# Cross attentions: weights, vectors and context loaded in the stage in front, output weights in the stage itself

## The edit

The weight matrices but `Wo`, the vectors and the context of each cross attention become tiles of a `CrossAttentionWeights`, allocated in a phase around both the stage in front and the cross attention. Their transfers are issued from SP in the stage in front: behind the second tile's load of `delD`, and behind the load of tile 4 of `recC`. The semaphore `loaded` is theirs. `Wo` is loaded at the start of the cross attention, on a semaphore of its own, for which VectorE waits ahead of `centre_output_weights`, and SP at the end. For the gated one the surrounding phase `xg_early` is new, with one more exit (clearing of semaphores and barrier); the phase `later` was there before but had no semaphores, so its exit now clears and meets a barrier as well.

```diff
--- before.py
+++ after.py
@@ -712,7 +712,7 @@
     return o_dram, g_dram
 
 
-def recurrence_close(nc, X, ones_mean, ident, w, o_dram, g_dram, later):
+def recurrence_close(nc, X, ones_mean, ident, w, o_dram, g_dram, later, following):
     HD = 16
     with Phase(nc, "recC") as pc:
         pair = lambda name, shape: [pc.sb(f"{name}{b}", shape) for b in range(2)]
@@ -767,6 +767,8 @@
             for n in range(2, TILES):
                 sp.wait_ge(og_done, n - 1)
                 load(n)
+                if n == 4:
+                    following.load(sp, w)
             sp.wait_ge(later_loaded, LATER_LOADS)
 
         @block.gpsimd
@@ -1013,7 +1015,27 @@
                     last_scale(n - 2)
 
 
-def cross_attention_stage(nc, X, ones_mean, ident, w, gated):
+class CrossAttentionWeights:
+
+    def __init__(self, ph, gated):
+        self.prefix = "L0_xattn" if gated else "L1_xattn"
+        self.names = ["Wq", "Wk", "Wv"] + (["Wg"] if gated else [])
+        self.vecs = ["qln_g", "qln_b", "kvln_g", "kvln_b", "bg"] if gated else ["bq", "bk", "bv", "bo"]
+        self.W = {n: ph.sb(n, [P, C2, D]) for n in self.names}
+        self.V = {n: ph.sb(n, [P, C2]) for n in self.vecs}
+        self.CTX = ph.sb("ctx", [P, C2, BATCH * 64])
+        self.loaded = ph.sem("loaded")
+        self.LOADED = 16 * (len(self.names) + len(self.vecs) + 1)
+
+    def load(self, sp, w):
+        sp.dma_start(self.CTX[:], w["ctx_1024"].rearrange("(c p) t -> p c t", p=P)).then_inc(self.loaded, 16)
+        for n in self.names:
+            sp.dma_start(self.W[n][:], w[f"{self.prefix}_{n}"].rearrange("(c p) o -> p c o", p=P)).then_inc(self.loaded, 16)
+        for n in self.vecs:
+            sp.dma_start(self.V[n][:], w[f"{self.prefix}_{n}"]).then_inc(self.loaded, 16)
+
+
+def cross_attention_stage(nc, X, ones_mean, ident, w, gated, early):
     HEADS, DH, KEYS = 16, D // 16, 64
     HC = HEADS // C2
     PAIRS = HEADS // 2
@@ -1022,16 +1044,14 @@
     HALF, HH = P // 2, HC // 2
     CT = BATCH * KEYS
     CHUNKS = NT // P
-    pre = "L0_xattn" if gated else "L1_xattn"
     with Phase(nc, "xg" if gated else "xp") as ph:
-        names = ["Wq", "Wk", "Wv", "Wo"] + (["Wg"] if gated else [])
-        W = {n: ph.sb(n, [P, C2, D]) for n in names}
-        vecs = (["qln_g", "qln_b", "kvln_g", "kvln_b", "bg"] if gated else ["bq", "bk", "bv", "bo"])
-        V = {n: ph.sb(n, [P, C2]) for n in vecs}
+        W, V = dict(early.W), early.V
+        W["Wo"] = ph.sb("Wo", [P, C2, D])
+        wo_loaded = ph.sem("wo_loaded")
         bias = {n: ph.sb(f"bias_{n}", [P, C2]) for n in (["q", "k", "v", "g"] if gated else [])}
         if not gated:
             bias = {"q": V["bq"], "k": V["bk"], "v": V["bv"]}
-        CTX = ph.sb("ctx", [P, C2, CT])
+        CTX = early.CTX
         CXC = ph.sb("ctx_centred", [P, C2, CT])
         CSQ = ph.sb("ctx_squared", [P, C2, CT])
         crstd = ph.sb("ctx_rstd", [P, CT])
@@ -1063,7 +1083,7 @@
         ps_s = [ph.ps(f"ps_s{b}", [P, HEADS * KEYS]) for b in range(2)]
         ps_t = ph.ps("ps_t", [P, PAIRS, P])
         bank = [ph.ps(f"bank{b}", [P, NT]) for b in range(2)]
-        loaded = ph.sem("loaded")
+        loaded = early.loaded
         masks_done = ph.sem("masks_done")
         prep = ph.sem("prep")
         full = [ph.sem(f"bank_full{b}") for b in range(2)]
@@ -1122,12 +1142,9 @@
 
         @block.sync
         def _(sp):
-            for n in names:
-                sp.dma_start(W[n][:], w[f"{pre}_{n}"].rearrange("(c p) o -> p c o", p=P)).then_inc(loaded, 16)
-            for n in vecs:
-                sp.dma_start(V[n][:], w[f"{pre}_{n}"]).then_inc(loaded, 16)
-            sp.dma_start(CTX[:], w["ctx_1024"].rearrange("(c p) t -> p c t", p=P)).then_inc(loaded, 16)
-        LOADED = 16 * (len(names) + len(vecs) + 1)
+            sp.dma_start(W["Wo"][:], w[f"{early.prefix}_Wo"].rearrange("(c p) o -> p c o", p=P)).then_inc(wo_loaded, 16)
+            sp.wait_ge(wo_loaded, 16)
+        LOADED = early.LOADED
         kv_src = CXC if gated else CTX
 
         @block.gpsimd
@@ -1428,6 +1445,7 @@
 
             def centre_output_weights():
                 Wo = W["Wo"]
+                dve.wait_ge(wo_loaded, 16)
                 nc.vector.tensor_reduce(wo_sum[:], Wo[:], AX.X, ALU.add).then_inc(wo_centred, 1)
                 dve.wait_ge(wo_centred, 1)
                 nc.vector.tensor_scalar(wo_sum[:], wo_sum[:], -1.0 / D, None, ALU.mult).then_inc(wo_centred, 1)
@@ -2056,7 +2074,7 @@
 
 
 
-def delta_stage(nc, X, ones_mean, ident, w):
+def delta_stage(nc, X, ones_mean, ident, w, following):
     HEADS, HD = 4, D // 4
     TAPS = 4
     HALO = TAPS - 1
@@ -2941,6 +2959,8 @@
                     if n >= 2:
                         sp.wait_ge(resid, n - 1)
                     sp.dma_start(x_in[n % 2][:], w["x"].rearrange("(c p) t -> p c t", p=P)[:, :, NT * n:NT * n + NT]).then_inc(x_loaded[n % 2], 16)
+                    if n == 1:
+                        following.load(sp, w)
 
             @block.tensor
             def _(pe):
@@ -3226,14 +3246,17 @@
                 nc.gpsimd.affine_select(out=ident[:], in_=ident[:], compare_op=ALU.not_equal, fill=1.0, base=0,
                                         pattern=[[-1, P]], channel_multiplier=1)
 
-        delta_stage(nc, X, ones_mean, ident, w)
-        cross_attention_stage(nc, X, ones_mean, ident, w, gated=True)
+        with Phase(nc, "xg_early") as ph:
+            gated = CrossAttentionWeights(ph, True)
+            delta_stage(nc, X, ones_mean, ident, w, gated)
+            cross_attention_stage(nc, X, ones_mean, ident, w, True, gated)
         expert_stage(nc, X, ones_mean, ident, w, sorted_in, sorted_out, zeros_written)
         o_dram, g_dram = recurrence_stage(nc, X, ones_mean, ident, w)
         with Phase(nc, "later") as ph:
             later = FeedForwardWeights(ph)
-            recurrence_close(nc, X, ones_mean, ident, w, o_dram, g_dram, later)
-            cross_attention_stage(nc, X, ones_mean, ident, w, gated=False)
+            plain = CrossAttentionWeights(ph, False)
+            recurrence_close(nc, X, ones_mean, ident, w, o_dram, g_dram, later, plain)
+            cross_attention_stage(nc, X, ones_mean, ident, w, False, plain)
             lora_ffn_stage(nc, X, ones_mean, out, later)
```

## What the kernel has to compute

```python
def _layernorm(x, axis=-1, eps=1e-05):
    m = jnp.mean(x, axis=axis, keepdims=True)
    v = jnp.var(x, axis=axis, keepdims=True)
    return (x - m) / jnp.sqrt(v + eps)
...
    def _L0_xattn_ref(q, k, v, qln_g, qln_b, kvln_g, kvln_b, Wq, Wk, Wv, Wg, bg, Wo):
...
    def _L1_xattn_ref(q, k, v, Wq, bq, Wk, bk, Wv, bv, Wo, bo):
...
        qh = (q @ Wq.T + bq).reshape(B, Nq, H, D).transpose(0, 2, 1, 3)
        kh = (k @ Wk.T + bk).reshape(B, Nkv, H, D).transpose(0, 2, 1, 3)
        vh = (v @ Wv.T + bv).reshape(B, Nkv, H, D).transpose(0, 2, 1, 3)
        scale = D ** (-0.5)
        attn = jax.nn.softmax(jnp.einsum('bhqd,bhkd->bhqk', qh, kh) * scale, axis=-1)
        out = jnp.einsum('bhqk,bhkd->bhqd', attn, vh)
        out = out.transpose(0, 2, 1, 3).reshape(B, Nq, C)
        return out @ Wo.T + bo
...
    x = _layernorm(x + _L0_attn_ref(x, ...), axis=-1)            # delta stage
    x = _layernorm(x + _L0_xattn_ref(x, ctx_1024, ctx_1024, ...), axis=-1)   # gated cross attention
    x = _layernorm(x + _L0_ffn_ref(x, ...), axis=-1)             # experts
    x = _layernorm(x + _L1_attn_ref(x, ...), axis=-1)            # recurrence
    x = _layernorm(x + _L1_xattn_ref(x, ctx_1024, ctx_1024, ...), axis=-1)   # plain cross attention
    x = _layernorm(x + _L1_ffn_ref(x, ...), axis=-1)             # feed forward
```

## Where the time went without the edit

| | |
|---|---|
| time, median of 3 runs | 3331.58 us (3326.59 to 3332.76) |
| the profiled execution's own time | 3324.01 us |
| its span in the profile | 3322.2 us |
| mean granted TensorE clock | 0.802 |
| PE busy | 2364.1 us (71%) |
| PEld busy | 1488.5 us (45%) |
| DVE busy | 1677.5 us (50%) |
| ACT busy | 1244.0 us (37%) |
| POOL busy | 378.3 us (11%) |

### Profiler output for the unedited kernel

How to read it: one execution, slowest core, us unless ns; L and a number is a source line. 1 busy time by engine, 2 the same in 40 slices (tenths; PEclk the granted TensorE clock), 3 DMA queues, 4 the chain that set the end, 5 groups by cost and what they waited for, 6 DMA issues and landing times. The chain is left out here.

```text
span 3322.2 us, 70395 instructions
## 1 busy us (share of the span) xinstructions
PE 2364.1 (71%) x29970; PEld 1488.5 (45%) x29971; DVE 1677.5 (50%) x2238; ACT 1244.0 (37%) x1744; POOL 378.3 (11%) x245
## 2 busy tenths in 40 slices
PE   5762177787567776088885796577777667776998
PEld 2321166676434334056553443365555533433443
DVE  4771722165735665311113434999889544765112
ACT  2662122255255654023331354233333234444332
POOL 1773000000001221300002100000000000222000
PEclk9885589798688988599997898665555578888999
DMA  3115055100010002400001233212110030000000
GB/s 124 76 76 153 11 116 124 68 1 1 26 45 1 0 1 104 166 24 28 28 28 48 85 145 132 56 46 69 45 45 18 19 121 29 0 0 0 13 13 25
DMA packets 200433, 175.24 MB, mean 53 GB/s; under 512 B 43120, under 2 KB 170688, under 8 KB 199648
## 3 DMA queue, kind: packets, MB, share of 16 engines
q1 hardware_dynamic: 197088, 162.79, 16.0%
q0 software_dynamic: 3072, 8.39, 0.8%
HBM read 101.90 MB, written 69.21 MB: 52 GB/s over the span
## 5 line engine op out<-in xcount | busy, mean ns | idle before, releaser
L1859 PE MATMUL moeC_ps_h<-moe_W,top_x_stream 128*128 x320 | 150.0, 612 | 44.4 <-ACT top_x_stream L1910 44.4
L399 PE MATMUL recB_ps_e<-recB_prod,recB_pick_head 128*32 128x224 f32 (+7 forms) x2048 | 128.2, 419 | 68.4 <-DVE recB_prod L625 66.4
L625 DVE TENSOR_TENSOR recB_prod<-recB_aq,recB_decayed 128x2048 f32<-128x2048 f32 (+14 forms) x120 | 163.6, 1363 | 16.1 <-DVE recB_decayed L619 0.5
L1958 DVE TENSOR_TENSOR top_x_stream<-moeC_ps_y,top_x_stream 128x256 f32<-128x256 f32 x40 | 17.0, 425 | 287.6 <-PE moeC_ps_y L1878 287.6
L1878 PE MATMUL moeC_ps_y<-moe_W,top_x_stream 128*128 x640 | 146.4, 382 | 2.6 <-ACT top_x_stream L1923 2.6
L1878 PEld LDWEIGHTS moeC_ps_y<-moe_W,top_x_stream 128*128 128x128 f32 x640 | 122.7, 192 | 36.5 <-issue 21.5
L450 PE MATMUL recB_ps_scan<-recB_R,recB_ZT 64*32 64x32 f32 x4096 | 101.9, 259 | 46.8 <-ACT recB_R L530 20.8
L399 PEld LDWEIGHTS recB_ps_e<-recB_prod,recB_pick_head 128*32 128x32 f32 x2048 | 76.7, 155 | 100.6 <-issue 83.1
L530 ACT ACTIVATE recB_R<-recB_ps_scan 64x512 f32<-64x512 f32 x128 | 69.8, 592 | 133.4 <-PE recB_ps_scan L437 133.4
L450 PEld LDWEIGHTS recB_ps_scan<-recB_R,recB_ZT 64*32 64x32 f32 x4096 | 91.6, 179 | 62.7 <-issue 51.3
L3110 PE MATMUL ffn_ps_h<-top_x_stream,later_w_fc 128*128 (+1 forms) x256 | 114.3, 605 | 5.0 <-ACTq L3141 5.0
(11 more groups left out here) (507 smaller groups left out, 5494.1 us busy)
## 6 DMA issues: line engine op xcount, KB each, us to landing
moe_W<-in_L_ffn_w SPq DMA_DIRECT2D x16, 1024.0 KB
sorted_in<-top_zeros SPq DMA_DIRECT2D x1, 5120.0 KB, 26.9
top_x_stream<-sorted_in SPq DMA_DIRECT2D x40, 128.0 KB, 2.0
sorted_out<-top_x_stream SPq DMA_DIRECT2D x40, 128.0 KB, 1.7
top_x_stream<-in_x SPq DMA_DIRECT2D x1, 4096.0 KB
del_vb<-delA_vb SPq DMA_DIRECT2D x8, 512.0 KB, 2.7
del_q<-delA_y_q SPq DMA_DIRECT2D x8, 512.0 KB, 3.5
del_k<-delA_y_k SPq DMA_DIRECT2D x8, 512.0 KB, 4.3
```

The costliest lines, as they stand in the source:

```text
L399: mm = nc.tensor.matmul(out[rows32(2 * odd + a)], pick_head[:, b, :], two[:, :, C2 * b + a, :, odd, 1:1 + CH - d], start=(b == 0), stop=(b ...
L625: nc.vector.tensor_tensor(out[:, :, :, 0:1 + L], both(aq_in[q][:])[:, :, :, d - 1:CH], decayed[:, :, 0:1 + L].unsqueeze(1).to_broadcast([P ...
L1859: mm = nc.tensor.matmul(ps_h[q][:, 512 * n:512 * n + 512], rowsT[:, q, c, :], W1[:, ds(e, 1), c, 512 * n:512 * n + 512].rearrange("p e f - ...
```

## A guess before measuring

Where the change acts, transfers of the cross attentions' own inputs bound the kernel. Gaps -15.2 us, exits +1.7, clock -0.5: 3331.6 - 14 = 3317.6 us, range 3310 to 3324.

## Timing with the edit

Run time stayed within half a per cent, down by 0.41%.

The changed kernel took 3317.35 us (3312.21 to 3318.17, 5 runs) beside 3329.85 us of the kernel before (3326.59 to 3332.76, 5 runs). The ratio is 0.9959, 95% interval 0.9945 to 0.9974: about 13.7 us less, with 8.7 to 18.3 in the interval; the two medians differ by 12.5 us. The changed kernel was run once more, in a comparison of its own, with the ratio 0.9963 (0.9951 to 0.9976). The forecast was 3317.6 us.

The account below looks back on a forecast made before the run.

Parts of the forecast that it names:

- Both gaps lie wholly on the path: Starts of gated and plain cross attention: idle gaps of 8.0 and 7.2 us set the end; removing them saves 15.2 us.
- The early loads cost their hosts nothing: Stages in front: early loads are free; in recC about 6 us of transfer fits between 2721.49 and 2733.20 us.
- `Wo`, issued at the start of the stage itself, lands in time: Gated cross attention: Wo alone, 256 KB, is wanted some 25 us behind the stage's start and lands far ahead.
- Two more phase exits, 1.5 to 2 us: Two added phase exits cost 0.75 to 1 us each, sized from a 0.75 us barrier behind delD; 1.7 in the sum.
- The clock rises sooner, 0.5 us: Both gaps: TensorE's clock stands at 0.50; shorter gaps may let it rise a little sooner, -0.5 us.
- The rival, a granted clock that falls by a quarter over 83 us and costs 19 us: One 83 us slice, 70% on TensorE: clock falls 0.8 to 0.6, 19 us lost, about 3337 us; chance of slower 0.02.

## Review

### Why the prediction was right, and which of its terms were not

**Main cause.** The gain is the two waits at the start of the cross attentions, in which no engine had work. Before, TensorE started 8.04 us behind the first issue in the gated one and 7.24 us in the plain one, released by the context as the last of the loads. In the changed kernel it starts after 0.17 and 0.29 us. That is 7.9 + 6.9 = 14.8 us out of a strictly serial chain, and the kernel became 12.3 to 13.7 us faster in two comparisons (ratios 0.9963 and 0.9959). That it is the place of issue is shown by the kernel with all of the change but that place: it kept both waits (7.2 and 6.9 us) and was not faster but 4.3 us slower than the kernel before (1.3 to 7.3). By the ratios the changed kernel is 16.6 to 18.0 us ahead of that one, with gaps 13.7 us shorter; the difference lies within the intervals.

**"Both gaps lie wholly on the path": held, shown best for the plain one.** With the plain one's inputs alone loaded early, 6.3 us were saved (2.7 to 10.0), against 7.0 in its trace. With the gated one's alone the gap fell from 8.0 to 0.2 us in the trace, but the total by only 2.3 us (from 6.0 saved to 1.3 lost), so that its gain is shown by the trace and not by the time. The halves add up to 8.6 us, less than the whole change saved, but each is uncertain by almost 4 us.

**"The early loads cost their hosts nothing": held for the transfers.** The hosts are the stages in front, which issue the loads: `delD`, the last part of the delta stage, takes 90.9 us from its first load to the gated stage's first issue both before and after, and `recC`, in front of the plain one, 134.8 and 135.2 us; over all eight profiles `recC` takes 134.0 to 135.2. The issues in `recC` ended at 2710.9 us and the next tile was asked for at 2718.2. The forecast read this pause one tile too late (2721.49 to 2733.20, behind the load of tile 5); the loads went behind that of tile 4, where the pause in the kernel before was as long:

```profile
2709.38 0.51 SPq L751 DMA_DIRECT2D recC_g<-rec_g  x1
2721.09 0.36 SPq L750 DMA_DIRECT2D recC_o<-rec_o  x1
```

That `Wo`, issued at the start of the stage itself, lands in time held too: in the changed kernel VectorE reads it 26.0 us behind its issue in the gated one and 9.5 us in the plain one, both times right behind its instruction in front. What was missed is that the new tiles move their hosts. In the four kernels with the phase around delta stage and gated attention, the front of the delta stage (from its first store of q to `delB`'s first load) took 325.0 to 325.4 us instead of 322.6 to 323.0, and the gated pipeline (from its first to its last exponential) 245.6 to 245.8 instead of 244.4 to 244.5. With the exit that is about 2.3 + 1.2 + 0.4 = 3.9 us. That would leave 4.0 us of gain for the gated half alone and a loss of 2.9 us with the loads back in the stage, and both lie within the intervals of what was measured (2.3 us saved, 6.0 saved to 1.3 lost; 4.3 us lost, 1.3 to 7.3). An unused tile of the same size around the delta stage brought the same longer first part of that front (201.9 us instead of 199.0 to 199.4) and 8117 ns instead of 7758 for GpSimd's product there, so addresses play a part in it; the front as a whole grew only by about 1.2 us, and the gated pipeline stayed at 244.4. That kernel's total went down, however, by 5.7 us (1.0 to 11.0), which no stretch explains. So totals of two kernels can differ by a few us for a reason that these runs do not show; the size of the side cost in the total stays open, and so does its mechanism in the gated pipeline.

**"Two more phase exits, 1.5 to 2 us": mis-sized.** An exit clears semaphores and meets at a barrier. The one behind the gated stage measured 0.4 us (from 32.9 to 33.3 or 33.4 us between the last exponential and the experts' first load). The 0.75 us from which it was sized are a whole stage change, and a second exit directly behind it added only these 0.4. At the program's end none shows: from the last store's issue to the end of the span it was 4.4 us before and after.

**"The clock rises sooner, 0.5 us": failed.** The 7.9 us behind the gated start ran at a granted clock of 0.50. From the centring of the context to the first exponential it took 40.4 us after and 40.3 before; in the plain one, from the first copy of the keys on, 13.9 and 13.7. TensorE has its slow start in full, only earlier.

**The rival, a granted clock that falls by a quarter over 83 us and costs 19 us: not seen; a smaller loss stays open.** The mean granted clock of the profiled executions was 0.802 before and 0.804 after, and no slice of the page's clock row lost more than one tenth. The plain attention's pipeline took 215.0 us in the changed kernel's profile and 211.7 in the one before, but the unchanged kernel profiled again took 215.0 as well, with a granted clock of 0.85 instead of 0.90 in its second half. From the first exponential there to the program's end, however, the three profiles with the plain inputs loaded early took 495.8 to 499.5 us and the five others 491.9 to 495.7. One program profiled twice differs by up to 3.5 us there, so this may be chance; the 6.3 us that the plain half saved (2.7 to 10.0), out of 7.0, leave room for a mean loss of up to 4.3 us.

The terms now sum to -14.8 + 0.4 = -14.4 us by the waits and the exit, and to -10.9 with the two side costs (2.3 us in the delta stage, 1.2 in the gated pipeline); 12.3 and 13.7 were measured, with intervals that hold both sums. So the forecast of 14 us had the cause right, while its total owes something to terms that offset each other: exits put 1.3 us too high, a clock term that wasn't there, and side costs left out. That the forecast time of 3317.6 us came within 0.3 us of the measured 3317.35 is luck: the forecast started from 3331.6 us, the kernel before took 3329.85 in the comparison, and the interval of the gain is almost 10 us wide.

### What to carry to other kernels

Where stages meet at a barrier, look at the first engine instruction behind it and at what released it: if that is a DMA, the whole gap can go by issuing the loads in the stage in front, wherever its queue has a pause. Here the gap was a train of issues (about 0.5 us each) and a landing of about 3 us, with the DMA engines 0.86 busy in between; whether fewer bytes alone would shorten it was not tried. A tile that outlives a stage can move others: compare the stages that the change doesn't touch in several profiles of each kernel before a difference of a few us is put down to it or to chance.

### What the runs showed of the hardware that was not expected

- With the loads issued in the stage itself and the vectors last, a vector of 1 KB released TensorE 2.9 us after its issue began in the gated stage and 3.5 us in the plain one, as late as a context of 256 KB did (3.0 to 3.4 us). The Trainium skill, "DMA: Bandwidth & Descriptors", Latency and other measured facts, speaks of a fixed cost of about 2 us for a DMA. All these times lie above it, but the DMA engines were busy with the loads issued before (0.89 over 5 us), so these runs do not isolate it.
- One elementwise product of 128 x 1024 on GpSimd took 3.2 us in one group and 7.76 us on average in another, up to 9.79. In the kernel before it started at 100.84 us and ended at 110.6, while VectorE worked through back-to-back scalar_tensor_tensor instructions until 108.4. The Trainium skill, "SBUF — State Buffer", Terms, says that VectorE and GpSimd arbitrate for one port pair, held for a full instruction, and that the loser blocks. The trace agrees with that: the product ended 2.2 us behind that train, and the shortest of the eight took 2.34 us in all. That a shift of all tiles by 10,280 bytes per partition makes it 0.2 to 0.4 us longer was only observed.
- Identical programs took 3.3 us more or less in one stage, with a granted clock of 0.85 or 0.90 over 106 us, and the recurrence's `recB` part, untouched by any edit, 612.5 to 620.9 us over the eight profiles.
